# Four graph layers on one core: both attention passes fetch each edge tile once, into a ring that the steps read by register

## The chip, the cores and the metric

The kernel runs on one core of a Trainium2 chip, as one program in one launch. The metric is the device time of one execution in microseconds (us), lower is better; the median of the runs counts.

The engines go by the names of the profile: PE (TensorE), DVE (VectorE), ACT (ScalarE), POOL (GpSimd) and SP (SyncE). Each has its own stream of instructions, and they meet at semaphores. An engine's queue (DVEq, POOLq and so on in the rows) also runs small instructions of its own: register arithmetic (FUSED_REGOPS, ALU_OP), loads of registers from memory (TENSOR_LOAD), waits (EVENT_SEMAPHORE).

## The reference, cut to what matters

6250 nodes with 128 features each, 100,000 edges sorted by their target `dst`. Four layers follow one another, each with a residual and a layer norm: an attention layer, a second attention layer with four heads, an edge MLP, and two graph convolutions. The change touches the two attention layers:

```
# layer 0, one head
h = x @ W_att.T + b ;  logits = leaky(h[src] @ a_src + h[dst] @ a_dst)
e = exp(logits) ;  alpha = e / (segment_sum(e, dst)[dst] + 1e-9)
h_neigh = segment_sum(alpha * (x @ W1.T + b1)[src], dst)
...
# layer 1, four heads of 32
attn = sum(Q[dst] * K[src], -1) * SCALE + edge_attr @ We
attn = where(attn >= 0, attn, 0.2 * attn) ;  e = exp(attn - max(attn))
agg = segment_sum(V[src] * e / segment_sum(e, dst)[dst], dst)
```

So for every edge a row of a table (layer 0: features and score, layer 1: key and value) is gathered by `src`, weighted, and summed by `dst`.

## The kernel before, in words

**Tiles and steps.** The edges lie in 782 tiles of 128 (`ET`), the nodes in tiles of 128, of which 49 are used. Since the edges are sorted by `dst`, an edge tile meets one node tile, or several where the node changes inside it. A *step* is one pair of an edge tile and a node tile. There are at most 782 + 48, and 832 with padding (`STEPS`). Steps go in groups of four (`G`), 208 groups. Below, "a step" of a pass means one such group of four; a ring of four groups (`RING`) holds their buffers.

**What a pass does for each group of steps.** POOL gathers four times 128 rows of the table (`gather`, L716), one indirect DMA for each step, into the `ring` part of the tile `arena`. The indices for it stand in `idx_now`, which ACT copies there for the group (`place`, L710). An edge tile that belongs to two steps is gathered twice: 832 gathers a pass for 782 tiles. DVE waits for the gathers (`arrived`, L706).

In the first pass DVE then adds the gathered scores (L1011, column `D + 1` of the four rows), ACT takes the exponential and multiplies the rows with it into `wide` (L1096), PE sums by node with a one-hot matrix (L1132), and DVE adds the sums, three groups later, into `acc` at the node's place (L1028). The places are read from the table `step_node` by loads of four registers (`load_nodes`, L732). Between these, DVE sorts the edges by source for the third layer (`sorting`, L815): from the groups' code one or two operations of 128x512 follow each group's last instruction. SP writes tables of the third layer's steps to DRAM meanwhile (L1072 to L1075), and POOL looks up seven blocks of the sorted edges (L1062).

In the second pass DVE multiplies the query rows with the four key rows (L1530, one instruction for all four steps), sums them up by head (L1534), adds the bias, takes maxima with a turn through PE, and multiplies the value rows of the group before with their weights (`widen`, L1509, again one instruction for four). Then it loads the four node registers and makes the one-hot matrix for two groups later (`turned_hot`, L1515).

**What sets the order.** Every engine's code is written out by hand in its own order. The first pass is unrolled; the second runs in a loop over four groups (`edge_rounds`, L106), as POOL does in both. POOL waits for `placed` of its own group and for the gathers of two groups earlier, then issues four gathers.

**The third layer** (edge MLP) already fetches every edge tile once: its steps read a ring by slots that registers hold (L2049, L2054, L2055), and wait for a count of landed groups from a table (`rows_of`, L1885 to L1890) that POOL raises after it has waited for the gathers itself (`landed`, L1876).

**Before the passes** DVE and POOL work out which edge tile and node belong to each step (`put_i`, `keys_done`), gather the 7 x 128 steps' edges row by row (L432 to L435), and PE turns them. SP writes small tables (`step_node`, `step_slot`, `step_need`) to DRAM, four bytes at a time (L394 to L399), and then the table of the first pass (L406).

Of the kernel before, what the change touches and what calls it, by code (L numbers as in the profile page):

```python
# [24 lines left out]
P = 128  # L25
D = 128
# [13 lines left out]
COLS = SB * P  # L40
CG = 8
# [81 lines left out]
def build(nc, x, edge_i, edge_f, W_att_w, W_att_b, W1_w, W1_b, W2_w, W2_b, a_vec,  # L123
# [3 lines left out]
    with ctx:  # L127
# [25 lines left out]
        step2_need_dram = nc.dram_tensor("step2_need_dram", [COLS], I32, kind="Internal").ap()  # L153
        rel1_dram = nc.dram_tensor("rel1_dram", [COLS * P], BF16, kind="Internal").ap()
# [9 lines left out]
        look = arena[:, 0:NT * D].rearrange("p (t c) -> p t c", t=NT)  # L164
        hotT_f = arena[:, NT * D:NT * D + RING * G * P].rearrange("p (a e) -> p a e", a=RING)
# [95 lines left out]
        bias = tabf[:, 0:COLS * H].rearrange("p (h s) -> p s h", h=H)  # L261
        accf = acc[:, :, :].rearrange("p t c -> p (t c)")
        keys = accf[:, 0:ET]
        one_row = accf[:, ET:2 * ET]
        src_f = accf[:, 2 * ET:2 * ET + COLS]
# [18 lines left out]
        assert at[0] <= keep  # L284
# [24 lines left out]
        need_i = sb("need_i", [P, SB], I32)  # L309

# [27 lines left out]
        rel1_made, rel1_out = sem("rel1_made"), sem("rel1_out")  # L338
        rel1_b = junk[:, 1, :].bitcast(BF16)[:, 0:COLS].rearrange("p (b e) -> p b e", b=SB)
# [3 lines left out]
        with nc.Block() as block:  # L343
            @block.sync
            def _(sp):
                with nc.allow_non_contiguous_dma(reason="last dst of each tile, columns of biases"):
# [52 lines left out]
                    sp.dma_start(step_need_dram.rearrange("(b p) -> p b", p=P), need_i[:, :]).then_inc(slots_out, 16)  # L399
                sp.wait_ge(t0_padded, 1)  # L400
                for b in range(NB):
                    if b == EARLY + 1:
                        sp.wait_ge(rel1_made, 1)
                        sp.dma_start(rel1_dram.rearrange("(b p e) -> p b e", p=P, b=SB), rel1_b).then_inc(rel1_out, 16)
# [8 lines left out]
                sp.wait_ge(rel1_out, 16)  # L413

# [27 lines left out]
            def _(dve):  # L442
# [32 lines left out]
                v.tensor_copy(put_i[:, :, :].rearrange("p a b -> p (a b)")[:, 0:SB], small[:, 1, 0:SB]).then_inc(keys_done, 1)  # L475
                ch(v.tensor_sub(small[:, 2, 0:SB], part[:, :], small[:, 1, 0:SB]))
# [20 lines left out]
                for m in (4, 2, 1):  # L497
# [41 lines left out]
                                 bank[7][:, after:after + more * SPAN].rearrange("p (n r) -> p n r", r=SPAN)[:, :, 0:RUN]))  # L539
                left = COLS - LONE * SPAN  # L540
# [39 lines left out]
                last.then_inc(rows_ready, 1)  # L580

                for b in range(SB):
# [4 lines left out]
                    ch(v.tensor_copy(src_f[:, at], c0[:, 0:P]))  # L587
# [6 lines left out]
                ch.wait()  # L594
                ch(v.tensor_copy(src_i[:, :], src_f))
# [25 lines left out]
            def _(pe):  # L621
# [35 lines left out]
                def edge_rows(b):  # L657
# [5 lines left out]
                    t_.transpose(c0[:, 0:P], got_if[:, b, 0:P], ident[:, :])  # L663
# [42 lines left out]
        def arrived(eng, i, g):  # L706

            eng.wait_ge(gathered[g], 16 * G * (gcount[0] + i + 1))
# [79 lines left out]
        l0_placed, l0_logit, l0_wide, l0_sum, l0_v, l0_p = (  # L788
# [1852 lines left out]
```

## Time and profile before

| | |
|---|---|
| median of 3 runs | 5574.82 us (5574.68 to 5576.71) |
| span of the profiled execution, first to last instruction | 5571.4 us |
| what lies around the span, median less span | 3.4 us |
| busy share of the span: POOL, DVE, PE, ACT | 69%, 59%, 57%, 27% |
| indirect gathers: first pass, second pass, MLP, convolutions | 832, 832, 784, 1536 |

The profile has no time of its own for the profiled execution beside the span, so the median of the runs stands for it. A busy share is a mean over stages with different limits. How the two attention passes go is read from the rows of their own stretches: when the gathers start, where an engine sat idle in front of an instruction, and what ended that idle time.

### The profile page before, as it was taken

The page shows a single profiled execution, that of the slowest core. Times are in us where ns is not written, and L with a number is a line of the kernel's source. Part 1 is how long each engine was busy: PE and PEld are TensorE (multiplying, and loading weights), DVE is VectorE, ACT ScalarE, POOL GpSimd, SP SyncE. Part 2 cuts the span into 40 slices and gives each one's busy share as a digit, 9 for nine tenths or more (in the row PEclk, how much of TensorE's full clock was granted, in tenths as well). Part 3 has the DMA queues.
Part 4 walks back from the last instruction along what each step waited for, and adds up shares of the span by engine and source line. Part 5 has one row for each costly group of instructions (what it writes and reads, how often), then busy time and mean ns, then how long its engine had stood idle before and what let it go on. Part 6 is the DMA issues. An engine that isn't in the chain of part 4 may idle for free. (4 is left out here: it accounts for less than half of the span.)

```text
span 5571.4 us, 93317 instructions
## 1 busy us (share of the span) xinstructions
PE 3152.1 (57%) x17051; PEld 2747.3 (49%) x17052; DVE 3266.1 (59%) x11491; ACT 1489.6 (27%) x5614; POOL 3852.1 (69%) x4022
## 2 busy tenths in 40 slices
PE   4444444356666666679888899544444444444443
PEld 3333333345555555567777777333334343333332
DVE  6887777666777777754444444444444444444445
ACT  2333433335555555442212222300000000000001
POOL 3777777745777777547777774377777757777774
PEclk7555555567877888775555555755555565556665
DMA  5222222214444444312222221122222122222222
GB/s 124 54 53 53 53 53 57 47 47 129 131 131 131 131 131 132 97 49 54 53 53 56 53 53 28 50 56 55 54 53 53 53 64 55 55 55 54 53 53 58
DMA packets 229010, 386.31 MB, mean 69 GB/s; under 512 B 88795, under 2 KB 129080, under 8 KB 228684
## 3 DMA queue, kind: packets, MB, share of 16 engines
q0 software_dynamic: 141920, 294.25, 20.7%
q1 hardware_dynamic: 82924, 87.72, 5.3%
q14 instruction: 243, 1.99, 0.1%
q8 instruction: 83, 1.36, 0.1%
q10 hardware_dynamic: 3840, 0.99, 0.1%
HBM read 356.11 MB, written 26.56 MB: 69 GB/s over the span
## 5 line engine op out<-in xcount | busy, mean ns | idle before, releaser
L2328 POOL DMA_INDIRECT arena<-table_gcn,idx_now x1536 | 1456.9, 948 | 634.9 <-issue 419.0
L2423 PE MATMUL pair<-arena,hotf 128*128 x3328 | 756.1, 419 | 1109.3 <-POOLq L1881 1043.6
L2423 PEld LDWEIGHTS pair<-arena,hotf 128*128 128x128 f32 x3328 | 705.9, 322 | 1152.4 <-issue 1152.4
L2440 DVE TENSOR_SCALAR hotf<-iota,rel_now,ew_now 128x128 f32<-128x128 f32 x1664 | 443.7, 365 | 999.5 <-PE pair L2426 921.7
L725 POOL DMA_INDIRECT arena<-table_attention,idx_now x832 | 812.6, 977 | 275.2 <-issue 206.3
L725 POOL DMA_INDIRECT arena<-table_key_value,idx_now x832 | 787.2, 946 | 275.8 <-issue 220.5
L1916 POOL DMA_INDIRECT arena<-table_edge_mlp,idx_now x784 | 752.6, 960 | 261.2 <-issue 211.5
L1132 PE MATMUL pair<-wide,hotf 128*128 128x130 f32 x1664 | 427.3, 436 | 646.6 <-ACT wide L1096 646.6
L1132 PEld LDWEIGHTS pair<-wide,hotf 128*128 128x128 f32 x1664 | 365.7, 323 | 711.2 <-ACT wide L1096 711.2
L2361 ACT COPY idx_now<-src_t 128x8 int32<-128x8 int32 x192 | 35.9, 197 | 1573.6 <-PE pair L2426 1222.3
L1468 PE MATMUL pair<-wide,hotf 128*128 128x132 f32 x1664 | 317.0, 349 | 232.2 <-DVE acc L1498 232.2
L2055 DVE TENSOR_TENSOR hot<-pair,arena 128x64 f32<-128x64 f32 x832 | 133.4, 224 | 480.6 <-POOLq L1881 465.8
L1468 PEld LDWEIGHTS pair<-wide,hotf 128*128 128x128 f32 x1664 | 270.2, 243 | 271.7 <-issue 270.6
L2017 PE MATMUL pair<-wide,hotf 128*128 128x64 f32 x1664 | 370.5, 415 | 0.0
L2017 PEld LDWEIGHTS pair<-wide,hotf 128*128 128x128 f32 x1664 | 351.3, 321 | 6.4
L1459 PE MATMUL pair<-arena 128*128 x1664 | 309.1, 348 | 8.5 <-DVE arena L1515 8.5
L1459 PEld LDWEIGHTS pair<-arena 128*128 128x128 f32 x1664 | 295.1, 266 | 9.1 <-issue 8.9
L1411 ACT ACTIVATE junk<-iota,rel_now 128x128 f32<-128x128 f32 x832 | 265.7, 390 | 18.5 <-ACT idx_now L713 13.1
L1096 ACT ACTIVATE wide<-arena,small 128x129 f32<-128x129 f32 x832 | 267.0, 393 | 0.0
L1530 DVE TENSOR_TENSOR junk<-pair,arena 128x512 f32<-128x512 f32 x208 | 143.9, 692 | 204.5 <-DMA arena<-table_key_value,idx_now 204.5
L2450 DVE TENSOR_TENSOR acc<-acc,pair 128x1024 f32 x208 | 251.8, 1211 | 19.6 <-PE pair L2426 19.6
L1001 DVE SCALAR_TENSOR_TENSOR junk<-iota,rel_now,arena 128x128 f32<-128x128 f32 x832 | 257.1, 345 | 0.0
(386 smaller groups left out, 5681.5 us busy)
## 6 DMA issues: line engine op xcount, KB each, us to landing
arena<-table_gcn SPq DMA_DIRECT2D x1920, 0.5 KB
arena<-table_gcn ACTq DMA_DIRECT2D x1920, 0.5 KB
key<-rel_dram SPq DMA_DIRECT2D x104, 256.0 KB, 3.5
arena<-rel_dram SPq DMA_DIRECT2D x52, 512.0 KB
arena<-table_gcn,idx_now POOLq DMA_INDIRECT x1536
arena<-table_attention,idx_now POOLq DMA_INDIRECT x832
arena<-table_key_value,idx_now POOLq DMA_INDIRECT x832
arena<-table_edge_mlp,idx_now POOLq DMA_INDIRECT x784
```

Source lines behind the costliest of these rows:

```text
L725: q_.indirect_dma_start(ring[:, slot, 0:width], None, table, bass.IndirectOffsetOnAxis(ap=idx_now[:, slot:slot + 1].bitcast(U32), axis=0)) ...
L1001: last = v.scalar_tensor_tensor(out=junk[:, 0, u * P:(u + 1) * P], in0=iota[:, :], scalar=rel_now[:, g * G + u:g * G + u + 1], in1=dst_sco ...
L1096: last = s_.activation(wide[:, g, u, 0:D + 1], ring[:, g * G + u, 0:D + 1], ACT.Identity, scale=small[:, g, u:u + 1])
L1132: last = t_.matmul(l0_bank(k, u), hotf[:, g, u, :], wide[:, g, u, 0:D + 2], start=True, stop=True)
L1411: last = s_.activation(away[:, u * P:(u + 1) * P], iota[:, :], ACT.Abs, scale=-1.0, bias=rel_now[:, g * G + u:g * G + u + 1])
L1459: last = t_.matmul(QB[g % 2][:, u * P:(u + 1) * P], hotT_f[:, g, u * P:(u + 1) * P], flat(look[:, bass.ds(nodes[u], 1), :]), start=True, s ...
L1468: last = t_.matmul(bank[SUM + 2 * (g % 2) + u // 2][:, (u % 2) * AW:(u % 2 + 1) * AW], hotf[:, g, u, :], wide[:, g, u, :], start=True, sto ...
L1916: q_.indirect_dma_start(mlp_ring[:, slot * EH:(slot + 1) * EH], None, t2, bass.IndirectOffsetOnAxis(ap=idx_now[:, slot:slot + 1].bitcast(U ...
L2017: last = t_.matmul(window[:, bass.ds(offset * EH, EH)], hot8[:, g % 2, u, :], s2[:, g % 2, u * EH:(u + 1) * EH], start=False, stop=(u == C ...
L2328: q_.indirect_dma_start(conv_ring[:, slot * D:(slot + 1) * D], None, table, bass.IndirectOffsetOnAxis(ap=idx_now[:, slot:slot + 1].bitcast ...
L2423: t_.matmul(window[:, bass.ds(offset * D, D)], hot8[:, g % 2, u, :], conv_ring[:, bass.ds(slot * D, D)], start=False, stop=False)
L2440: last = v.tensor_scalar(out=hot8[:, g % 2, u, :], in0=iota[:, :], scalar1=rel_now[:, at], scalar2=ew_now[:, at], op0=ALU.is_equal, op1=AL ...
```

## The change

Both passes now walk over edge tiles on POOL and over steps on the other engines.

POOL fetches the 196 groups of four edge tiles in order, 784 gathers a pass, from the index table `src_i` itself, into `tile_ring` of 20 slots (5 groups, `SLOT_GROUPS`). Before it fetches group j it waits until the last group of steps that reads group j-5 is done (`free_at`, 16 registers loaded at a time). After its second gather it waits until group j-1 has landed, and raises a semaphore `landed` for the others (`tile_landed`).

The steps read the slots by registers. A table `walk` has for each group of steps four slots and the number of the tile group that must have landed, five words; DVE (and ACT in the first pass) loads them for the next group (`load_slots`). One instruction for four tiles becomes four with a register's address each: L1011 on DVE in the first pass, L1530 and L1509 on DVE in the second. ACT's four in the first pass get a register's address. `idx_now` and its copies on ACT go.

The tables are made before the first pass: some small DVE operations for the slots, two writes to DRAM by SP and two reads back, and the free times. `src_i` is copied from the turned tile rows, so that seven transposes and their copies go. In the first pass the lookups of the sorted edges stand ahead of POOL's group 188 of 196, where they stood ahead of group 196 of 208; POOL's loops are unrolled.

```diff
+TILE_GROUPS = -(-ET // G)
+SLOT_GROUPS = 5
+WALK = G + 1
+LOOKUP_AT = 188
...
+        tile_ring = arena[:, NT * 3 * D // 2 + (RING - SLOT_GROUPS) * G * 2 * D:NT * 3 * D // 2 + RING * G * 2 * D].rearrange("p (s d) -> p s d", s=SLOT_GROUPS * G)
...
+                    sp.wait_ge(walk_made, 1)
+                    sp.dma_start(walk_slot_dram.rearrange("(b p) -> p b", p=P), walk_slot_i[:, :]).then_inc(walk_out, 16)
+                    sp.dma_start(walk_need_dram.rearrange("(b p) -> p b", p=P), walk_need_i[:, :]).then_inc(walk_out, 16)
                 sp.wait_ge(t0_padded, 1)
                 for b in range(NB):
                     if b == EARLY + 1:
+                        sp.wait_ge(rows_ready, 1)
+                        sp.wait_ge(walk_out, 32)
...
+                            sp.dma_start(by_group[:, :, 0:G], walk_slot_dram[0:STEPS].rearrange("(one k u) -> one k u", one=1, u=G)).then_inc(walk_in, 16)
+                            sp.dma_start(by_group[:, :, G], walk_need_dram[0:STEPS].rearrange("(one k u) -> one k u", one=1, u=G)[:, :, G - 1]).then_inc(walk_in, 16)
...
-            for now, every in columns + ((idx_now, src_i),):
+            for now, every in columns:
...
-        def gather(pool, i, g, past, table, width, placed):
-            k = i * RING + g
-            pool.wait_ge(placed, k + 1)
-            if past >= 2:
-                j, h = later(i, g, -2)
-                pool.wait_ge(gathered[h], 16 * G * (gcount[0] + j + 1))
-            pool.sem_inc(rounds, 1)
+        def tile_landed(pool, j, landed):
+
+            pool.wait_ge(gathered[j % RING], 16 * G * (gcount[0] + j // RING + 1))
+            pool.sem_inc(landed, 1)
...
+        def gather(pool, j, table, width, landed, done, regs):
+
+            if j >= SLOT_GROUPS:
+                n = j - SLOT_GROUPS
+                *loaded, bounded = regs
+                if n % len(loaded) == 0:
+                    end = min(n + len(loaded), TILE_GROUPS - SLOT_GROUPS)
+                    pool.reg_load(loaded[0:end - n], free_at[:, n:end])
+                pool.reg_alu(bounded, loaded[n % len(loaded)], 0, ALU.max)
+                pool.wait_ge(done, pool.snap(bounded, min_val=0, max_val=GROUPS - 1) + 1)
+                pool.sem_inc(rounds, 1)
             for u in range(G):
-                slot = g * G + u
-                q_.indirect_dma_start(ring[:, slot, 0:width], None, table, bass.IndirectOffsetOnAxis(
-                    ap=idx_now[:, slot:slot + 1].bitcast(U32), axis=0)).then_inc(gathered[g], 16)
+                if u == G // 2 and j:
+                    tile_landed(pool, j - 1, landed)
+                t, slot = j * G + u, (j * G + u) % (SLOT_GROUPS * G)
+                q_.indirect_dma_start(tile_ring[:, slot, 0:width], None, table, bass.IndirectOffsetOnAxis(
+                    ap=src_i[:, t:t + 1].bitcast(U32), axis=0)).then_inc(gathered[j % RING], 16)
...
+        def load_slots(eng, regs, k, g):
+            eng.reg_load(regs[g % 2], walk[0:1, bass.ds(k * WALK, WALK)])
+
+        def row_of(eng, regs, g, u):
+
+            return bass.ds(eng.snap(regs[g % 2][u], min_val=0, max_val=SLOT_GROUPS * G - 1), 1)
+
+        def landed_for(eng, regs, bounded, g):
+
+            eng.reg_alu(bounded, regs[g % 2][G], 0, ALU.max)
+            return eng.snap(bounded, min_val=0, max_val=TILE_GROUPS - 1) + 1
...
-                    arrived(dve, i, g)
-                    ch.wait()
-                    ch(v.tensor_add(lg[:, g, 0, 0:G], ring[:, g * G:(g + 1) * G, D + 1], small[:, g, G:2 * G]))
+                    dve.wait_ge(l0_landed, landed_for(dve, slots, needed, g))
+                    ch.wait()
+                    for u in range(G):
+                        last = v.tensor_add(lg[:, g, 0, u:u + 1], tile_ring[:, row_of(dve, slots, g, u), D + 1], small[:, g, G + u:G + u + 1])
+                    ch(last)
...
-                    v.tensor_tensor(out=wide[:, g, :, 0:D].rearrange("p u (h d) -> p u h d", h=H),
-                                    in0=ring[:, g * G:(g + 1) * G, D:2 * D].rearrange("p u (h d) -> p u h d", h=H),
-                                    in1=wide[:, g, :, D:AW].unsqueeze(3).to_broadcast([P, G, H, HD]), op=ALU.mult).then_inc(l1_wide, 1)
+                    for u in range(G):
+                        last = v.tensor_tensor(out=wide[:, g, u, 0:D].rearrange("p (h d) -> p h d", h=H),
+                                               in0=tile_ring[:, row_of(dve, slots, g, u), D:2 * D].rearrange("p one (h d) -> p (one h) d", h=H),
+                                               in1=wide[:, g, u, D:AW].unsqueeze(2).to_broadcast([P, H, HD]), op=ALU.mult)
+                    last.then_inc(l1_wide, 1)
...
-                    ch(v.tensor_tensor(out=prod.rearrange("p (u d) -> p u d", u=G), in0=QB[g % 2][:, :].rearrange("p (u d) -> p u d", u=G),
-                                       in1=ring[:, g * G:(g + 1) * G, 0:D], op=ALU.mult))
+                    for u in range(G):
+                        at = slice(u * D, (u + 1) * D)
+                        last = v.tensor_tensor(out=prod[:, at], in0=QB[g % 2][:, at], in1=flat(tile_ring[:, row_of(dve, slots, g, u), 0:D]), op=ALU.mult)
+                    ch(last)
...
                     if past >= 2:
                         load_nodes(dve, regs, k - 2, g - 2)
+                    if left:
+                        load_slots(dve, slots, k + 1, g + 1)
                     if left > 1:
                         turned_hot(*later(i, g, 2))
```

The next two fences show DVE's instructions in the second pass, from the widening of the group before to the one-hot and the sums behind it; ISA is register arithmetic, TENSOR_LOAD a load of registers, in brackets stand the semaphores that an instruction waits for. First the kernel before:

```order
L1508 REGISTER_ALU
L1509 TENSOR_TENSOR wide<-arena,wide 128x4x128 [waits l1_prob]
L733 ISA
L733 TENSOR_LOAD step_node
L1514 ISA
L1515 TENSOR_SCALAR arena<-key,part 128x512 [waits l1_rel_in1]
L1498 ISA [waits l1_acc1]
```

The same place of the changed kernel, where the lines have other numbers (L1588 is the widening, L799 `load_nodes`, L783 `load_slots`, L787 `row_of`, L1595 `turned_hot`):

```order
L787 ISA [waits l1_prob]
L1588 TENSOR_TENSOR wide<-arena,wide 128x128
L787 ISA
L1588 TENSOR_TENSOR wide<-arena,wide 128x128
...
L799 ISA
L799 TENSOR_LOAD step_node
L783 ISA
L783 TENSOR_LOAD tab
L1595 TENSOR_SCALAR arena<-key,part 128x512 [waits l1_rel_in1]
L1576 ISA [waits l1_acc1]
```

One instruction has become four, each with register arithmetic ahead of it, and a second register load stands ahead of the one-hot.

In the first pass, DVE before the change, from the addition of the scores to the next group's one-hot (a group in which no sort operation stands; where one does, it follows the register load):

```order
L1011 TENSOR_TENSOR lg<-arena,small 128x4 [waits l0_vector,gathered3]
L1028 ISA [waits l0_acc2]
L1028 TENSOR_TENSOR acc<-acc,pair 128x130
L1014 SCALAR_TENSOR_TENSOR lg<-lg 128x4 [waits l0_vector]
L733 TENSOR_LOAD step_node
L736 ISA
L998 TENSOR_TENSOR hotf<-iota,rel_now 128x512 [waits l0_placed]
```

And after it, in a group with two sort operations (L893); L1081 is the addition, L791 bounds the number of the landed group, L1099 is the sum into `acc`, L1085 the leaky step:

```order
L791 ISA
L787 ISA [waits l0_vector,l0_landed]
L1081 TENSOR_TENSOR lg<-arena,small 128x1
L787 ISA
L1081 TENSOR_TENSOR lg<-arena,small 128x1
...
L1099 ISA [waits l0_acc2]
L1099 TENSOR_TENSOR acc<-acc,pair 128x130
L1085 SCALAR_TENSOR_TENSOR lg<-lg 128x4 [waits l0_vector]
L799 TENSOR_LOAD step_node
L783 TENSOR_LOAD tab
L893 TENSOR_TENSOR hotT<-hot 128x4x128 [waits sort_vector]
```

The addition stands four times with an address ahead of each, and again a second register load stands ahead of what follows.

POOL in the first pass before the change, in its loop over groups:

```order
L718 REGISTER_ALU
L725 DMA arena<-table_attention,idx_now 128x130 [waits l0_placed,gathered3]
L725 DMA arena<-table_attention,idx_now 128x130 x3
L718 REGISTER_ALU
L721 ISA [waits l0_placed]
L725 DMA arena<-table_attention,idx_now 128x130 [waits gathered0]
```

And after it, two groups of its unrolled row; L765 is the load of the free times, L773 a gather:

```order
L765 TENSOR_LOAD tab
L766 ISA
L773 DMA arena<-table_attention,src_i 128x130 [waits l0_wide]
L773 DMA arena<-table_attention,src_i 128x130
L773 DMA arena<-table_attention,src_i 128x130 [waits gathered0]
L773 DMA arena<-table_attention,src_i 128x130
L766 ISA
L773 DMA arena<-table_attention,src_i 128x130 [waits l0_wide]
```

The wait for ACT's indices is gone; a wait for ACT's last use of the slots stands ahead of the first gather, and a wait for the group before ahead of the third.

## Rows read from the trace of the kernel before

**Rows 1.** Gathers by source line: duration ns min/median/max, first and last start us, forms.

```profile
L725 POOL DMA_INDIRECT arena<-table_attention,idx_now x832: 938/944/1836, 101.9 to 1187.1; - x167
L725 POOL DMA_INDIRECT arena<-table_key_value,idx_now x832: 942/946/1436, 1293.7 to 2332.5; - x167
L1916 POOL DMA_INDIRECT arena<-table_edge_mlp,idx_now x784: 940/944/1473, 2436.9 to 3427.2; - x196
```

**Rows 2.** Source lines L1011, L1530; below each, idle time before it (us, times).

```profile
L1011 DVE TENSOR_TENSOR lg<-arena,small x208: 149/164/232, 108.4 to 1190.7; 128x4 f32<-128x4 f32 x104
...
  DMA arena<-table_attention,idx_now: 238.1, 198
...
L1530 DVE TENSOR_TENSOR junk<-pair,arena x208: 690/692/693, 1300.9 to 2336.5; 128x512 f32<-128x512 f32 x104
...
  DMA arena<-table_key_value,idx_now: 204.5, 208
```

**Rows 3.** Timeline of DVE, first pass, one step: start us, us, [idle before <-releaser].

```profile
704.79 0.16 DVE L1011 TENSOR_TENSOR lg<-arena,small 128x4 f32<-128x4 f32 x1 [0.72 <-DMA arena<-table_attention,idx_now]
704.91 0.29 DVE L1028 TENSOR_TENSOR acc<-acc,pair 128x130 f32 x1
705.12 0.16 DVE L1014 SCALAR_TENSOR_TENSOR lg<-lg 128x4 f32<-128x4 f32 x1
705.39 1.33 DVE L824 TENSOR_TENSOR hotT<-hot 128x512 f32<-128x512 f32 x2
...
709.72 0.22 DVE L1011 TENSOR_TENSOR lg<-arena,small 128x4 f32<-128x4 f32 x1 [0.69 <-DMA arena<-table_attention,idx_now]
```

**Rows 4.** The page's first part: busy us (share of the span) xinstructions.

```profile
PE 3152.1 (57%) x17051; PEld 2747.3 (49%) x17052; DVE 3266.1 (59%) x11491; ACT 1489.6 (27%) x5614; POOL 3852.1 (69%) x4022
```

**Rows 5.** Register instructions of DVE's queue by source line, columns as in rows 1.

```profile
L733 DVEq TENSOR_LOAD <-step_node x416: 337/346/602, 100.7 to 2345.4; - x139
L2049 DVEq TENSOR_LOAD <-tab x104: 596/604/614, 2442.7 to 3428.5; - x104
L1888 DVEq TENSOR_LOAD <-tab x104: 303/316/324, 2443.4 to 3429.2; - x104
L2054 DVEq FUSED_REGOPS  x832: 78/78/93, 2448.1 to 3432.7; - x167
L1889 DVEq FUSED_REGOPS  x104: 114/114/127, 2443.7 to 3429.6; - x104
```

**Rows 6.** Timeline of DVE, second pass, one step and the next one's begin.

```profile
1800.40 0.69 DVE L1530 TENSOR_TENSOR junk<-pair,arena 128x512 f32<-128x512 f32 x1 [0.86 <-DMA arena<-table_key_value,idx_now]
1801.01 0.16 DVE L1503 COPY neg_max<-small 128x4 f32 x1
...
1802.64 0.69 DVE L1509 TENSOR_TENSOR wide<-arena,wide 128x512 f32<-128x512 f32 x1
1803.27 0.51 DVE L1515 TENSOR_SCALAR arena<-key,part 128x512 f32<-128x512 bf16 x1
...
1804.33 0.15 DVE L1556 SCALAR_TENSOR_TENSOR small<-small 128x1 f32<-128x1 f32 x1
1805.39 0.69 DVE L1530 TENSOR_TENSOR junk<-pair,arena 128x512 f32<-128x512 f32 x1 [0.90 <-DMA arena<-table_key_value,idx_now]
```

**Rows 7.** Timeline of DVE in the MLP pass, around the register loads of one step.

```profile
2763.86 0.48 DVE L2075 MEMSET pair<- 128x512 f32 x1 [0.18 <-DVE acc L2072]
2764.26 0.41 DVE L2045 TENSOR_SCALAR hotT<-arena,part 128x1024 bf16<-128x1024 bf16 x1
2765.51 1.28 DVE L2055 TENSOR_TENSOR hot<-pair,arena 128x64 f32<-128x64 f32 x8 [0.83 <-issue]
```

**Rows 8.** Timeline of DVE before the passes: its longest wait there.

```profile
55.44 0.77 DVE L568 TENSOR_TENSOR arena<-pair,b 128x264 f32<-128x264 f32 x2 [17.39 <-DMA table_attention<-arena]
```

**Rows 9.** Source lines L1074, L1075, SP's table writes in the first pass: issue to landing.

```profile
DMA to landing us min/median/max: 10.1/10.1/10.1
...
DMA to landing us min/median/max: 11.4/11.4/11.4
```

More of the change, by code:

```diff
@@ L402, in _ @@
                     if b == EARLY + 1:
+                        sp.wait_ge(rows_ready, 1)
+                        sp.wait_ge(walk_out, 32)
+                        with nc.allow_non_contiguous_dma(reason="slots and need of each group of steps side by side"):
+                            by_group = walk.rearrange("one (k c) -> one k c", c=WALK)
+                            sp.dma_start(by_group[:, :, 0:G], walk_slot_dram[0:STEPS].rearrange("(one k u) -> one k u", one=1, u=G)).then_inc(walk_in, 16)
+                            sp.dma_start(by_group[:, :, G], walk_need_dram[0:STEPS].rearrange("(one k u) -> one k u", one=1, u=G)[:, :, G - 1]).then_inc(walk_in, 16)
                         sp.wait_ge(rel1_made, 1)
@@ L413, in _ @@
                 sp.wait_ge(rel1_out, 16)
+                sp.wait_ge(walk_in, 32)
             @block.gpsimd
@@ L580, in _ @@
                 last.then_inc(rows_ready, 1)
+                last_step = kv_row[:, 0:(TILE_GROUPS - SLOT_GROUPS) * G].rearrange("one (j u) -> one j u", u=G)[:, :, G - 1]
+                ch(v.tensor_copy(free_f, last_step))
+                ch.wait()
+                ch(v.tensor_scalar(out=free_at, in0=free_f, scalar1=2, scalar2=None, op0=ALU.logical_shift_right))
                 for b in range(SB):
@@ new lines, in slot_regs @@
+        def slot_regs(eng, name):
+            return [[eng.alloc_register(f"{name}{j}{c}") for c in range(WALK)] for j in range(2)]
+        def load_slots(eng, regs, k, g):
[5 more added lines that the diff above has]
+            return eng.snap(bounded, min_val=0, max_val=TILE_GROUPS - 1) + 1
@@ L1041, in _ @@
                 load_nodes(dve, regs, 0, 0)
+                load_slots(dve, slots, 0, 0)
                 unrolled(step_and_load)
@@ L1052, in _ @@
                 pool.wait_ge(t0_out[1], 16 * (NB // 2))
-                for g in range(RING):
-                    gather(pool, 0, g, g, t0, D + 2, l0_placed)
-                with pool.Fori(1, ITERS - 3) as i:
-                    for g in range(RING):
-                        gather(pool, i, g, RING, t0, D + 2, l0_placed)
+                regs = free_regs(pool, "l0_free")
+                for j in range(LOOKUP_AT):
+                    gather(pool, j, t0, D + 2, l0_landed, l0_wide, regs)
                 pool.wait_ge(sort_steps, 1)
@@ L1062, in _ @@
                     q_.indirect_dma_start(key[:, b * P:(b + 1) * P], None, sorted_dram, at).then_inc(sort_got, 16)
-                for k in range(LOOKED_UP, GROUPS):
-                    gather(pool, k // RING, k % RING, RING, t0, D + 2, l0_placed)
+                for j in range(LOOKUP_AT, TILE_GROUPS):
+                    gather(pool, j, t0, D + 2, l0_landed, l0_wide, regs)
             @block.sync
@@ L1369, in build @@
         (l1_placed, l1_away, l1_hot, l1_hotT, l1_q, l1_gm, l1_gmB, l1_neg, l1_p, l1_wide, l1_sum,
-         l1_v) = (sem(f"l1_{n}") for n in (
-             "placed", "away", "hot", "hotT", "query", "group_max", "group_max_spread", "neg_top", "prob", "wide", "sum", "vector"))
+         l1_v, l1_landed) = (sem(f"l1_{n}") for n in (
+             "placed", "away", "hot", "hotT", "query", "group_max", "group_max_spread", "neg_top", "prob", "wide", "sum", "vector", "landed"))
         l1_rel_in = [sem(f"l1_rel_in{n}") for n in range(2)]
@@ L1380, in _ @@
                 pool.wait_ge(t1_out[1], 16 * (NB // 2))
-                edge_rounds(pool, lambda i, g, past, left: gather(pool, i, g, past, t1, 2 * D, l1_placed))
+                regs = free_regs(pool, "l1_free")
+                for j in range(TILE_GROUPS):
+                    gather(pool, j, t1, 2 * D, l1_landed, l1_wide, regs)
             @block.sync
@@ L1563, in _ @@
                     turned_hot(0, g)
+                load_slots(dve, slots, 0, 0)
                 edge_rounds(dve, step)
```

62 lines of the change are left out of this document (46 added, 16 removed).

## The prediction

> **What bounds the kernel now.** The first attention pass runs from 101.9 us to about 1190 us and the second from 1293.7 to about 2336 us [rows 1]. I read the gathers first. In the second pass POOL starts 832 of them in 1038.8 us, one every 1.250 us; in the first one every 1.306 us, stretched in places. POOL is one long row of gathers in both.
>
> Next, who waits for them. DVE's first reading of gathered data in a step (L1011 in the first pass, L1530 in the second) waits for a gather's DMA in 198 and in 208 of 208 steps, 238.1 us and 204.5 us in sum [rows 2]. A step takes 5.003 us in the second pass ((2336.5-1300.9)/207) and 5.228 us in the first. So POOL sets the pace, by four gathers a step, and DVE follows with little room: 204.5/208 = 0.98 us a step in the second pass, 1.14 in the first, most often 0.7 [rows 2, 3]. All other engines are busy less than DVE over the whole span [rows 4]. The room on DVE is what the change may spend, so the forecast hangs on it.
>
> **What the change removes.** 48 gathers a pass. At the second pass's pace that is 48 x 1.25 = 60 us, and as much or slightly more in the first. A step then costs POOL 196 x 5.00 / 208 = 4.71 us. This is the gain if DVE keeps up with 4.71 us.
>
> **POOL's own additions cost nothing.** Each group now waits for its slots, and half way for the landing of the group before. The MLP pass already has POOL wait for landings between gathers, and starts one every (3427.2-2436.9)/783 = 1.265 us [rows 1], near the 1.250 without. The cover is the gathers already handed to POOL; without it a wait of some 0.3 us a group would cost 196 x 0.3 = 59 us a pass. The load of 16 free-times, once in 16 groups, lies under the same cover.
>
> **What the change adds on DVE in the second pass.** Without its idle time a step takes 5.00 - 0.98 = 4.02 us; some 0.13 us of the idle time are register work behind the step's last instruction that no gather can shorten (an estimate, from the 0.078 and 0.114 us of the register rows [rows 5]). I take 4.15. To this come:
> - The product in four pieces. One product holds DVE for 0.61 us (1800.40 to 1801.01, [rows 6]). A PSUM operation of 130 columns holds it for 0.21 us (704.91 to 705.12, [rows 3]); four of 128 take 0.80. Plus 0.19.
> - Ahead of the first piece the landing number is bounded (0.114 us, L1889 is of that form) and a slot becomes an address (0.078 us, L2054) [rows 5]. Plus 0.19.
> - From the widening to the next one-hot (L1509 to L1515) now 0.63 us pass [rows 6]; DVE's instruction queue does one load of four registers meanwhile, 0.346 us [rows 5]. In the change the widening is four pieces with an address each. L2055 is such work: eight pieces in 1.28 us, one every 0.15 [rows 7], so the last is handed over 0.45 us after the first. Only then come the two register loads, 0.346 us and a new one of five words, with 0.08 us ahead of each for its address (as L2054) and about 0.05 between register instructions (what the 0.15 leave). A load of one word takes 0.316 us, of four 0.346, of eight 0.604 [rows 5]; for five I take 0.41, on the line between four and eight, with 0.35 and 0.604 as bounds. 0.45 + (0.08+0.35) + (0.08+0.41) + 4 x 0.05 + 0.1 for handing over = 1.67 us. Plus 1.04.
>
> That DVE really stands still behind register loads is in the MLP pass: L2045 ends at 2764.67, and L2055 starts at 2765.51 after 0.83 us in which it waited for nothing but issue [rows 7]. Between them stand a load of eight and one of one word.
>
> Sum: 4.15 + 0.19 + 0.19 + 1.04 = 5.57 us a step. That is over POOL's 4.71 and over today's 5.00. So DVE becomes the bound and the pass grows by 207 x (5.57-5.003) = **117 us**. With 0.604 us for the load it is 207 x 0.76 = 157 us; with 0.35 it is 105.
>
> The Trainium skill (Perfetto Trace Analysis, section Optimizing Scalar/DVE Operations) gives a fixed overhead per DVE instruction, about 60 ns on SBUF and 125 ns on PSUM, and advises larger operations where the engine is full. By that alone three more products and three more widenings cost 0.56 us a step, an estimate from that page; the step would stand at 4.71, right at POOL's pace. The trace has the split product's overhead at 0.19/3 = 63 ns each, and the register work on top of it.
>
> **The first pass.** One addition of four columns becomes four of one, each with an address: three more at 0.15, plus 0.45. A load of five words stands between L1014 and the sort's operations, where the engine now idles about 0.1 us behind a load of four (705.12 + 0.16 to 705.39, [rows 3]): plus 0.46. The landing number: plus 0.11. Sum 1.02 us against a room of 0.7 in a step full of sorting. The pass has 1190.7-108.4 = 1082 us, less 238 idle = 844, plus 207 x 1.02 = 1055: 27 us less than now. Some steps near the end carry no sorting and will still wait for POOL; I take **-20 us**. Bounds: with 0.604 for the load +15, with less -60 (POOL's pace). What is late next: POOL, which waits for slots; its stretched gathers, the seven lookups and the slow table writes then lie under DVE's work.
>
> **Before the passes.** Two more tables are written by SP ahead of the table that DVE waits 17.39 us for [rows 8]. In the first pass two such writes together land in 11.4 us where the first of them took 10.1 [rows 9]: 1.3 us for a further one, so **+3 us** (0 to 10, if they queued in full). Seven transposes and seven copies fall away, some small DVE work is added where it waits anyway: nothing. ACT loses one copy of three a step and gains a register load; it is busy 27% [rows 4].
>
> **Sum.** The profiled span is 5571.4 us, the median 5574.8, so 3.4 us lie around it. 5574.8 + 117 - 20 + 3 = **5675 us**. 0.2% (11 us) is about what a measurement of this kernel can tell from no change.
>
> **Rivals.**
> - The change does what it says: DVE's queue runs ahead of the engine and the register work vanishes under it. For: in the second pass L1515 follows L1509 without idle time today [rows 6]. Against: the 0.83 us of [rows 7]. Then the second pass costs 4.15 + 0.19 + 0.17 (widening in pieces) = 4.51 a step, under 4.71; both passes fall to POOL's pace, 5574.8 - 60 - 60 + 3 = 5458 us. It decides where the additions stay below 4.71 - 4.15 = 0.56 us. By that page of the Trainium skill alone it would end here too, at 4.71.
> - The five words cost as much as eight, 0.604 us, since they cross a step of the load's cost: second pass +157, first +15, together 5574.8 + 157 + 15 + 3 = 5750 us. For: 0.316 to 0.346 to 0.604 is no straight line from one word.
> - Half of the register work is hidden: second pass 4.85 to 5.1 us a step, -32 to +20, first pass -40 to -20: 5506 to 5578 us.
> - POOL is held up by its landing wait, 59 us a pass, with DVE's work hidden: 5458 + 118 = 5576. Against: the MLP pass's pace [rows 1]. It shares the chance of the case before.
>
> **How the numbers follow.** Register work shows, load at 0.35 to 0.45 (5630 to 5710): 0.53. Load at 0.604 (5710 to 5790): 0.22. Half hidden or POOL held up (5506 to 5600): 0.11. All hidden (5440 to 5480): 0.14. The range 5550 to 5780 leaves out the hidden case, and of the others the ends; the likeliest case's own is 5630 to 5710. Slower by over 0.2%: 0.53 + 0.22 + 0.03 = 0.78. Within: 0.05. Faster: 0.14 + 0.03 = 0.17.
>
> **What would show it.** In the profile of the change: gathers 784 a pass; in the second pass no more DVE waits for a gather, DVE idle behind issue in front of `turned_hot`'s instruction by about 0.8 us a step, steps of 5.4 to 5.8 us; POOL with idle time that DVE's widening ends. In the first pass steps of 5.1 to 5.3 us while the sort runs. The register load of five words is seen directly. I am wrong if DVE still waits for gathers in the second pass, or if that idle time is below 0.3 us.

## The result and the profile after

The changed kernel takes 5959.8 us in the median (5951.4 to 5964.2, 4 runs) beside 5575.3 us before (5574.7 to 5576.7, 4 runs): 1.0688 times as long, 95% interval 1.0675 to 1.0701, or 384 us more. The forecast was 5675 us within 5550 to 5780. The direction was right; the time lies far above the range.

First where it went. These are the gathers of the changed kernel by source line, columns as in [rows 1]:

```profile
L773 POOL DMA_INDIRECT arena<-table_attention,src_i x784: 938/945/1872, 109.7 to 1291.1; - x196
L773 POOL DMA_INDIRECT arena<-table_key_value,src_i x784: 940/946/1192, 1404.3 to 2708.4; - x196
```

With [rows 1] and the spans, the stretches are, from the first and last start of the gathers (us):

```
                             before    after   difference   forecast
until the first gather        101.9    109.7      + 7.8        +3
gathers of the first pass    1085.2   1181.4      +96.2       -20
between the passes            106.6    113.2      + 6.6         0
gathers of the second pass   1038.8   1304.1     +265.3      +117
up to the MLP pass            104.4    118.2      +13.8         0
the rest                     3134.5   3131.7      - 2.8         0
span                         5571.4   5958.3     +386.9
```

Next, who waits. Two lines of DVE in the list by source line, with the idle time before them (us, times): the first readers of gathered data, which [rows 2] shows for before.

```profile
L1612 DVE TENSOR_TENSOR junk<-pair,arena x832: 278/281/293, 1411.9 to 2725.1; 128x128 f32<-128x128 f32 x167
...
  issue: 80.6, 200
  POOLq L752: 7.6, 8
...
L1081 DVE TENSOR_TENSOR lg<-arena,small x832: 158/160/231, 116.4 to 1302.0; 128x1 f32<-128x1 f32 x167
...
  POOLq L752: 10.6, 5
```

L752 is where POOL raises `landed`. The waits for data are gone: 7.6 and 10.6 us stand where 204.5 and 238.1 us stood. DVE is late now, and POOL waits for it. The waits of the second pass (engine, line, for what: us in total, times, longest):

```profile
POOL arena L773 <- DVE wide L1588: 362.8, 175, 8.1
...
DVE arena L1595 <- issue: 272.7, 206, 1.5
```

DVE's largest idle time stands ahead of the one-hot L1595, 1.32 us a step, and nothing but its own instruction queue ends it. The timeline of one step of the second pass (columns as in [rows 6]):

```profile
2000.09 0.88 DVE L1612 TENSOR_TENSOR junk<-pair,arena 128x128 f32<-128x128 f32 x4 [0.31 <-issue]
...
2001.22 0.68 DVE L1616 TENSOR_REDUCE lg<-junk 128x16 f32<-128x512 f32 x1
...
2002.57 0.90 DVE L1588 TENSOR_TENSOR wide<-arena,wide 128x128 f32<-128x128 f32 x4
2004.92 0.53 DVE L1595 TENSOR_SCALAR arena<-key,part 128x512 f32<-128x512 bf16 x1 [1.45 <-issue]
...
2006.00 0.15 DVE L1641 SCALAR_TENSOR_TENSOR small<-small 128x1 f32<-128x1 f32 x1
2006.46 0.29 DVE L1612 TENSOR_TENSOR junk<-pair,arena 128x128 f32<-128x128 f32 x1 [0.31 <-issue]
```

From widening to one-hot pass 2.35 us; before it was 0.63 [rows 6], and the forecast said 1.67. In this gap stand the two register loads. The new one is L783, five words; L799 is the old one, four words. The last five rows are L783 alone in five consecutive steps of the second pass:

```profile
L783 DVEq TENSOR_LOAD <-tab x416: 582/1187/1207, 109.8 to 2722.1; - x139
...
L783 DVEq TENSOR_LOAD <-tab x1: 587/587/587, 1991.0 to 1991.0; - x1
L783 DVEq TENSOR_LOAD <-tab x1: 1187/1187/1187, 1997.3 to 1997.3; - x1
L783 DVEq TENSOR_LOAD <-tab x1: 1189/1189/1189, 2003.7 to 2003.7; - x1
L783 DVEq TENSOR_LOAD <-tab x1: 1187/1187/1187, 2010.0 to 2010.0; - x1
L783 DVEq TENSOR_LOAD <-tab x1: 593/593/593, 2016.4 to 2016.4; - x1
```

So the load costs 1.19 us and not 0.41, nor the 0.604 of eight words in [rows 5]. Every fourth is half as long, and that is the clue: a row of the table is 20 bytes, so every fourth begins on a multiple of 16 bytes from the table's start. Mean: (3 x 1.187 + 0.59)/4 = 1.04 us.

The first pass shows the same behind its loads (DVE timeline, cf. [rows 3]); there 0.1 us stood ahead of the sort's operations before:

```profile
703.31 0.29 DVE L1099 TENSOR_TENSOR acc<-acc,pair 128x130 f32 x1
703.52 0.16 DVE L1085 SCALAR_TENSOR_TENSOR lg<-lg 128x4 f32<-128x4 f32 x1
704.99 1.29 DVE L893 TENSOR_TENSOR hotT<-hot 128x512 f32<-128x512 f32 x2 [1.32 <-issue]
```

### The profile page after: what moved, and what is told of

Its sections match the earlier page's. It is cut to its first block and busy times, and to the rows that moved or that the text cites. A ratio compares the mean times of both kernels' runs of the same rounds, so it can differ in the third digit from the quotient of the medians.

```text
span 5958.3 us, 99031 instructions
## 1 busy us (share of the span) xinstructions
PE 3257.4 (55%) x17044; PEld 2864.8 (48%) x17045; DVE 3485.8 (59%) x13374; ACT 1486.4 (25%) x5195; POOL 3769.4 (63%) x3926
## 5 line engine op out<-in xcount | busy, mean ns | idle before, releaser
L773 POOL DMA_INDIRECT arena<-table_key_value,src_i x784 | 742.4, 947 | 584.9 <-DVE wide L1588 362.8
L773 POOL DMA_INDIRECT arena<-table_attention,src_i x784 | 777.5, 992 | 405.7 <-issue 214.5
L1207 PEld LDWEIGHTS pair<-wide,hotf 128*128 128x128 f32 x1664 | 370.3, 327 | 809.3 <-ACT wide L1167 809.3
L1544 PE MATMUL pair<-wide,hotf 128*128 128x132 f32 x1664 | 380.4, 399 | 496.8 <-DVE acc L1576 496.5
L1544 PEld LDWEIGHTS pair<-wide,hotf 128*128 128x128 f32 x1664 | 326.5, 288 | 543.3 <-issue 541.5
L1535 PE MATMUL pair<-arena 128*128 x1664 | 363.3, 393 | 9.7 <-DVE arena L1595 9.7
L2103 PEld LDWEIGHTS pair<-wide,hotf 128*128 128x128 f32 x1664 | 352.9, 322 | 6.5
L1535 PEld LDWEIGHTS pair<-arena 128*128 128x128 f32 x1664 | 349.7, 309 | 10.6 <-issue 10.6
L1167 ACT ACTIVATE wide<-arena,small 128x129 f32 x832 | 267.5, 392 | 11.3 <-issue 0.3
L1595 DVE TENSOR_SCALAR arena<-key,part 128x512 f32<-128x512 bf16 x208 | 103.1, 496 | 275.6 <-issue 272.7
```

Of the source, the lines that this page charges most:

```text
L773: q_.indirect_dma_start(tile_ring[:, slot, 0:width], None, table, bass.IndirectOffsetOnAxis(ap=src_i[:, t:t + 1].bitcast(U32), axis=0)).th ...
L1167: last = s_.activation(wide[:, g, u, 0:D + 1], flat(tile_ring[:, row_of(act, slots, g, u), 0:D + 1]), ACT.Identity, scale=small[:, g, u:u ...
L1207: last = t_.matmul(l0_bank(k, u), hotf[:, g, u, :], wide[:, g, u, 0:D + 2], start=True, stop=True)
L1535: last = t_.matmul(QB[g % 2][:, u * P:(u + 1) * P], hotT_f[:, g, u * P:(u + 1) * P], flat(look[:, bass.ds(nodes[u], 1), :]), start=True, s ...
L1544: last = t_.matmul(bank[SUM + 2 * (g % 2) + u // 2][:, (u % 2) * AW:(u % 2 + 1) * AW], hotf[:, g, u, :], wide[:, g, u, :], start=True, sto ...
L2103: last = t_.matmul(window[:, bass.ds(offset * EH, EH)], hot8[:, g % 2, u, :], s2[:, g % 2, u * EH:(u + 1) * EH], start=False, stop=(u == C ...
```

## The experiments

**The theory (A)** from these rows: a register load that begins on a multiple of 16 bytes reads four words at once, any other reads word by word; these loads stand where DVE's queue has nothing left to hide them. **Rivals:** five words are too many wherever they start, or two engines hinder each other at the table (B); the split pieces and POOL's waits, not the loads, set the step (C). The stretches below are taken as in the table above, from each run's own gathers. A run with five words in rows of 32 bytes (e1) has no time: its table did not fit into the core's memory beside the other tiles.

**Four words a group (e2).** The landing number goes into the fourth slot's word.

```diff
-            eng.reg_load(regs[g % 2], walk[0:1, bass.ds(k * WALK, WALK)])
+            *slot, need = regs[g % 2]
+            eng.reg_load(slot, walk[0:1, bass.ds(k * G, G)])
+            eng.reg_alu(need, slot[G - 1], 5, ALU.logical_shift_right)
+            eng.reg_alu(slot[G - 1], slot[G - 1], 31, ALU.bitwise_and)
```

> The landing number is put into the fourth slot's word (times 32), so that a group of steps has 4 words (16 bytes), loaded at once and taken apart by two register operations. Theory A: the load takes about 0.35 us, the two operations some 0.12, so a step saves 1.04 - 0.47 = 0.57 us, 118 us a pass, and the time is about 5725 us. Theory B (contention at the table): the load stays over 0.8 us and the time over 5850. Theory C: loads short, time over 5900.

Measured: 5768.2 us, 1.0336 of before (1.0318 to 1.0353). The load takes 0.343 us, and 204 us of the span go: 93 in the first pass, 101 in the second. C falls, and of B the part on two engines, since ACT still reads the same table. That five words are too many wherever they start is not tested here; against it stand the loads of 0.59 us above, and the next run. The time is 43 us above the forecast, since each pass saved less than the 118 us said: widening to one-hot got shorter by 0.54 us a step, 1.04 less the load of 0.34 and 0.16 for the two operations with their gaps; in the first pass DVE waits for landings again (25.8 us, 10.6 in the changed kernel); and the median lies 12 us above the profiled run.

**The same, one word off (e5).** One edit against e2:

```diff
-        walk = tabf[0:1, COLS * H:COLS * H + STEPS].bitcast(I32)
+        walk = tabf[0:1, COLS * H + 1:COLS * H + 1 + STEPS].bitcast(I32)
```

> The run with four words a group (e2) once more, with the table begun one word (4 bytes) later and nothing else changed: as many words, as many loads, but none starts on a multiple of 16 bytes. Theory A (a load that starts there reads four words at once, any other reads word by word): each load goes from 0.34 us to about 0.97 (one word 0.316, five words 1.187, so 0.218 for each more), VectorE loses 0.63 us a step in both passes, 90 to 130 us each, and the time goes from 5768 to 5950 to 6000 us. Rival B (the number of words sets the load's time): the loads stay at 0.34 us and the time within 10 us of 5768.

Measured: 6016.2 us, 1.0778 (1.0760 to 1.0796). The load's row in e2:

```profile
L790 DVEq TENSOR_LOAD <-tab x416: 336/343/353, 112.2 to 2523.5; - x139
```

and in e5, where nothing but the start differs:

```profile
L790 DVEq TENSOR_LOAD <-tab x416: 958/965/982, 113.8 to 2778.4; - x139
```

Four bytes of offset cost 248 us. The forecast of 0.97 us a load, four single words, is met within 5 ns; the time is 16 us above its range. This shows the start address as the cause; the number of words is the same, so the number alone (B) falls too.

**The loads moved (e3), five words as in the changed kernel.** First pass: behind the one-hot. Second pass: behind the long sum, with four sets of registers.

```diff
                     v.tensor_tensor(out=hotf[:, g, :, :], **hots(g))
+                    if left:
+                        j, h = later(i, g, 1)
+                        load_nodes(dve, regs, j * RING + h, h)
+                        load_slots(dve, slots, j * RING + h, h)
                     add(0)
...
                     ch(v.tensor_reduce(out=lg[:, g, 0, :], in_=prod.rearrange("p (a d) -> p a d", d=HD), axis=AX.X, op=ALU.add))
+                    if left:
+                        load_slots(dve, slots, k + 1, g + 1)
                     add_step(1)
```

> The loads stay as in the changed kernel (5 words every 20 bytes) but VectorE issues them earlier: in the first pass right behind the one-hot (0.68 us), in the second right behind the long sum over products (0.68 us; the registers get four sets). Theory A (what counts is that the queue reads registers while the engine has nothing to do): the long operation hides some 0.6 us of each load, the idle time before the second pass's next one-hot (1.3 us a step) nearly goes and some 0.5 us comes up behind the sum; each pass gives back some 125 us, about 5710 us in all. Rival D (a register load waits until the engine has finished what stands before it, so that nothing can hide it): no gain, 5930 to 5980.

Measured: 5729.0 us, 1.0258 (1.0241 to 1.0275). The loads take 1.19 us as before. The second pass falls by 116 us to 1187.8, the first by 114 to 1067.3. The waits of DVE in the second pass, where the one-hot L1595 had 272.7 us:

```profile
DVE acc L1576 <- issue: 94.6, 151, 0.7
...
DVE arena L1595 <- issue: 18.4, 99, 0.3
```

What is left of the load comes up behind the sum, 0.63 us in 151 steps, as A said (it put some 0.5 us there; the time is 19 us above its 5710). Rival D falls: the queue reads registers while the engine works.

**e2's and e3's edits together (e4).**

> The edits of the two runs before together. Theory A: the second pass's loads (0.35 us and two register operations) are hidden whole behind the sum, so the step falls from 6.34 by the 1.27 us of idle time to about 5.07 us, 263 us in all; the first pass's two loads (0.35 us each) and the operations stand almost whole behind the one-hot, the step falls from 5.73 to POOL's 4.8 to 5.0 us, 150 to 190 us; the time is about 5525 us, under that of the kernel before (5575). Rival E (the split pieces and POOL's waits set the steps once the loads are hidden): 5600 to 5700.

Measured: 5625.5 us, 1.0073 (1.0056 to 1.0090). This is rival E's time. The first pass is at POOL's pace (1072.3 us), where DVE waits 139.1 us for landings. The second takes 1083.7 us and not 1050: its step is 5.2 us. There E's reason holds only in part: ahead of the product DVE waits 15.7 us for landings, but 81.4 us behind issue, for its own queue.

**The node numbers' register work later (e6), second pass.** Their addresses behind the split product, their load behind the next one-hot.

```diff
-                    add_step = back(*later(i, g, -3)) if past >= 3 else lambda u: None
                     dve.wait_ge(l1_landed, landed_for(dve, slots, needed, g))
...
                     ch(last)
+                    add_step = back(*later(i, g, -3)) if past >= 3 else lambda u: None
                     add_step(0)
...
-                    if past >= 2:
-                        load_nodes(dve, regs, k - 2, g - 2)
                     if left > 1:
                         turned_hot(*later(i, g, 2))
+                    if past >= 2:
+                        load_nodes(dve, regs, k - 2, g - 2)
```

> The run with four words and loads moved (e4, 5625 us), and in the second pass the register work on node numbers moved too: its four address operations (0.195 us) stand behind the split product where they stood ahead of it, and the load of the node numbers (0.35 us) behind the next one-hot where it stood ahead. Theory A (VectorE's queue still sets the second pass, step 5.15 us with 0.31 us of idle time ahead of the product and 0.1 to 0.2 ahead of the one-hot): the step falls by 0.2 to 0.3 us to POOL's own pace, 41 to 62 us in all, 5565 to 5585 us, the time of the kernel before. Rival E (POOL's wait for the slots or TensorE holds the step): 5610 to 5630.

Measured: 5597.3 us, 1.0034 (1.0024 to 1.0043); the second pass falls by 25 us to 1058.5, half of what was expected. Neither range holds the time.

**Landings waited for later (e9), and two small things more (e10).** e9 changes `if u == G // 2 and j:` to `if u == G - 1 and j:` in the gather. e10 also bounds the landing number at the load and computes the slots from a quotient.

> The run e6 (5597 us), and GpSimd waits for the landing of the tile group before last only ahead of the fourth gather of a group, not ahead of the third. Theory A: GpSimd's wait there (36 us in 32 waits in the second pass) goes, 10 to 30 us less where GpSimd sets the pace; where VectorE sets it the time stays: 5570 to 5597 us. Rival G (VectorE hears of each landing one gather, 1.25 us, later and falls behind): 5610 to 5650 us.

> As e9, and the bound on the landing number is worked out at the load (hidden) and not at the wait (0.12 us ahead of the product), and the slots come from a quotient, in 7 fewer preparing steps. Theory A: VectorE's step in the second pass falls by 0.05 to 0.1 us, 10 to 20 us, the preparation by some 2 us: 5555 to 5585 us, at or a little under the kernel before. Rival: VectorE's step stays at 5.0 us and the time at 5590 to 5600.

Measured: e9 5590.3 us, 1.0017 (1.0007 to 1.0026); e10 5576.9 us, 0.9998 (0.9989 to 1.0008). Both lie in theory A's ranges. So e10 has the time of before: 1061.1 us in the first pass (24 less than before), 1042.4 in the second (3.6 more), 7.8 more ahead of them and 7.8 more up to the MLP pass.

**The one-hot on ACT (e11), and the same in the kernel before (e12).**

```diff
-                    v.tensor_scalar(out=hotT_f[:, g, :], in0=rel1_rows[:, g // 2, g % 2 * G * P:(g % 2 + 1) * G * P], scalar1=part[:, 0:1],
-                                    scalar2=None, op0=ALU.is_equal).then_inc(l1_hotT, 1)
...
+                    s_.activation(hotT_f[:, g, :], rel1_rows[:, g // 2, g % 2 * G * P:(g % 2 + 1) * G * P], ACT.Abs, scale=-1.0,
+                                  bias=part[:, 0:1]).then_inc(l1_far, 1)
+                    act.wait_ge(l1_far, k + 1)
+                    s_.activation(hotT_f[:, g, :], hotT_f[:, g, :], ACT.Relu, scale=-1.0, bias=1.0).then_inc(l1_hotT, 1)
```

> The run e10 (5577 us), and in the second pass the one-hot of the spread edge rows (0.5 us on VectorE) is made by ScalarE in two operations (an absolute difference, then one minus it, cut at zero). Theory A (with one fetch a tile, VectorE's step of 4.95 us, not POOL, sets the second pass): VectorE's step falls by 0.4 us, below POOL's 4.71 us and what the gathers are stretched, so the pass falls from 1043 to 990 to 1015 us and the time to 5525 to 5550 us. Rival (ScalarE, with some 1.2 us more a step, keeps VectorE waiting for its weights, or POOL is already the bound): 5570 or more.

> The kernel before with the same one-hot on ScalarE and nothing else. Theory A (there POOL sets the second pass with 832 gathers, and VectorE waits 0.9 us a step): no change, 5570 to 5585 us. Rival (the one-hot on VectorE cost time there too): 5530 to 5560 us.

Measured beside before at 5593.5 us in these runs: e11 5574.7 us, 0.9968 (0.9958 to 0.9978), the first that beats it, by 0.3%; e12 5607.1 us, 1.0023 (1.0011 to 1.0034). Before itself is some 15 us slower in these runs than in the others. By its number e11 lies in the rival's range; against before it gains 0.3%, 17 us, on e10, where A expected 27 to 52. e12 lies above both of its ranges, 13.6 us above before. So the offload pays with single fetches and not without, as A said, but little: the second pass is 1026.6 us where 990 to 1015 were expected. The waits of DVE there show why:

```profile
DVE junk L1632 <- issue: 43.3, 159, 0.7
DVE acc L1602 <- issue: 43.1, 197, 0.3
DVE junk L1632 <- POOLq L761: 27.8, 34, 7.3
```

The load of the node numbers, which lay under the one-hot, comes up ahead of the addition L1602, 0.22 us a step. And DVE waits 27.8 us for landings (8.7 in e10): of the rival's two reasons POOL's pace shows in part, while DVE's waits for ACT's weights are 0.7 us.

**A load off the boundary in the kernel before (e7), and with split pieces (e8).** DVE reads its node numbers from a copy that begins one word late.

```diff
+        off_node = tabf[0:1, COLS * H + 1:COLS * H + 1 + STEPS].bitcast(I32)
...
-                        load_nodes(dve, regs, k - 2, g - 2)
+                        load_nodes(dve, regs, k - 2, g - 2, off_node)
```

> The kernel before, in which VectorE alone loads its four node numbers in both attention passes from a copy of their table that begins one word off a multiple of 16 bytes. Theory A: each load goes from 0.35 to 0.97 us, 0.62 us more a step; VectorE waited 0.9 us a step for the gathers in the second pass and 1.1 in the first, so all of it goes into that wait and the time stays at 5575 to 5590 us. Rival F (a longer register load costs its time wherever it stands): 0.62 us on 208 steps twice, about 5830 us.

> As e7, and the product, the widening and the first pass's add on VectorE in four pieces each (with fixed slots, no registers). Theory A: the second pass's step without waits is 4.15 + 0.62 + 0.19 + 0.20 = 5.16 us against POOL's 5.00, so 33 us more; the first pass adds 0.45 + 0.62 = 1.07 us against 1.15 of waiting, 0 to 20 us; 5605 to 5630 us. Rival (the pieces add nothing that counts): 5575 to 5590; rival F: over 5830.

Measured: e7 5598.6 us, 1.0039 (1.0028 to 1.0051); e8 5590.6 us, 1.0017 (1.0007 to 1.0027). The loads take 0.968 us in both. e7 lies 9 us above A's range, e8 14 us below A's and just above its rival's. Rival F's 5830 is far off: the cost goes into the wait for the gathers, which falls from 204.5 us [rows 2] to 106.2 in e7's second pass. Of e7's 20 us in the span 17 are in the second pass, where POOL's gathers themselves got longer. The two groups by line (busy us, mean ns), in the kernel before

```profile
L725 POOL DMA_INDIRECT arena<-table_key_value,idx_now x832 | 787.2, 946 | 275.8 <-issue 220.5 <-DMA arena<-table_key_value,idx_now 32.3 <-ACT idx_now L713 23.1
```

and in e7:

```profile
L727 POOL DMA_INDIRECT arena<-table_key_value,idx_now x832 | 803.4, 966 | 275.9 <-issue 219.6 <-DMA arena<-table_key_value,idx_now 33.5 <-ACT idx_now L715 22.8
```

In e8 the split pieces cost nothing beside e7: load and widening pieces overlap in part (0.62 us for both together from widening to one-hot, not 0.82), and the step without waits is some 4.97 us (with the forecast's estimate of 0.26 at its end), just under POOL's 5.00, not 5.16.

## Why the prediction was wrong

**The step that failed** is "for five I take 0.41, on the line between four and eight, with 0.35 and 0.604 as bounds". The mean is 1.04 us, 0.63 more, and outside both bounds. The loads of four and eight words used for the line come from tables with rows of 16 and 32 bytes; the new table's rows have 20, and no line of [rows 5] is such a load. The diff did show the 20 bytes, and the trace of before does hold such loads, which the prediction did not read: ACT loads row numbers for the convolutions in pieces whose starts and sizes the code gives (L2378 to L2381).

```profile
L2309 ACTq TENSOR_LOAD <-tab x270: 489/1309/2733, 3555.1 to 5335.1; - x135
```

Taken apart by their order, 30 of each, eleven words that begin on a multiple of 16 bytes take 1.38 us in the median, eleven that begin one word later 2.57, and five that begin three words later 1.31.

0.63 us on 207 steps is 130 us in each pass, 260 of the 287 us by which the profiled span exceeds the forecast's (5958.3 - 5671.6).

**The rest of the second pass's step**, as means over 192 steps (us), from the starts of the instructions:

```
                          before   forecast   after    e2 (load 0.343)
product to sum             0.94      1.13      1.15       1.15
sum to widening            1.30      1.30      1.38       1.38
widening to one-hot        0.61      1.67      2.23       1.69
one-hot to last            1.05      1.05      1.05       1.05
last to next product     (0.26)      0.45      0.56       0.60
step                     (4.15)      5.57      6.37       5.86
```

(In brackets: as taken in the forecast without the wait for gathers. The forecast's lines add up to 5.60, since it took 0.63 where the mean is 0.61.) The split product, the landing number and the chain of register work were sized right to within 0.1 us, and e2, whose load and two register operations of 0.045 us take 0.43 us, near the 0.41 forecast, meets the 1.67 us. Two terms were missing, 0.08 us ahead of the widening and 0.11 to 0.15 at the step's end, where every fourth step also has the loop's branch: some 40 us in all. The stretch of L1612 on DVE grew by 277.6 us ((2725.1 - 1411.9) - (2336.5 - 1300.9)) against 117. Of these 161 us the load makes 130 and the other lines some 45, less 15, by which the rest of the chain to the one-hot came out shorter than forecast.

**The first pass.** The additions were put at 1.02 us in a mean room of 1.14; with 0.63 more the room was gone. The forecast's own sum with the measured load, 844 + 207 x 1.65 = 1186 us, is what L1081 shows (1302.0 - 116.4 = 1185.6). That it fits to the microsecond is partly luck: the additions come to 1.55 us a step and not 1.65, and some 16 us of idle time are left. e2 brings it to 1088.1 us, e3 and e4 to 1067 and 1072: so the mechanism, DVE's room, was right and the same load was mis-sized.

**POOL's additions cost nothing:** nearly right. e9, which moves the landing wait, gains 11 us in the first pass and 2 in the second. **Before the passes:** +3 was 7.8, within its bounds of 0 to 10. Unforeseen were 20 us after the last gathers of both passes, where DVE, now behind, has more steps left to do: its last first reading starts 10.9 and 16.7 us after the last gather, where it was 3.6 and 4.0. Up to the MLP pass e4, e6 and e9 to e11 keep 112 to 113 of the 118 us.

**The rival "all hidden" (5458 us)** never came. e10 hides nearly all register work and stands at 5577. Its second pass is DVE's, not POOL's, at 5.0 us a step: DVE waits 8.7 us for landings there, POOL 47.8 us for the widening. In its first pass POOL sets the pace (it waits 4.6 us for slots) and fetches 48 tiles less, worth 60 us, but gained 24: a gather takes 1.021 us there in the mean, and took 0.977 before (800.7 us/784 and 812.6/832), which alone is 784 x 0.044 = 34 us.

## What to carry to other kernels

A register load is priced by where it begins as well as by its words: lay tables for it out in rows of 16 bytes, and pack a fifth number into the other four's words. Where a queue's register work cannot be made short, issue it right behind the engine's longest instruction, not ahead of the next one. And before spending a wait of DVE's, add up the whole step from start to start: what fits costs little (e7 and e8 lose 20 and 11 us of the 257 by which their loads are longer), what does not is paid on every step.

## What the runs showed of the hardware

Four words that begin on a multiple of 16 bytes take 0.343 us on DVE and the same four one word later 0.965 (e2, e5; 0.311 and 0.910 on ACT), five words 0.59 or 1.19. That a load off the boundary goes word by word fits these times (one word takes 0.316 [rows 5], and (1.187 - 0.316)/4 = 0.218 for each of three more makes 0.97), but no run shows the single reads. The Trainium skill (Runtime: NRT & Kernel Launch, section Instruction fetch mechanics) states about 200 ns for each register loaded, even in bulk, for the loads that the runtime puts in. The loads here, from tables on the core, come near it off the boundary, (1.187 - 0.965)/1 = 0.22 us for one word more; on it they do not, at 0.343/4 = 0.086 us a word.

POOL's gathers get longer in some runs, with as many rows fetched by each: 946 to 966 ns in e7's second pass, 977 to 1021 in e10's first. In e7 DVE is no busier than before, 79% of the second pass's gathers in both (837.9 us of 1056.5, 820.3 of 1039.8). All 52 gathers over 0.99 us in e7's second pass (before has 4) run beside the one-hot L1517, and a fifth of the others do; they hold the whole growth, 17 us. The Trainium skill (SBUF — State Buffer, section SBUF: two separate sides) has GpSimd locked out of a port it shares with VectorE during some VectorE operations, so that it cannot write descriptors; a lengthening beside one operation of DVE agrees with that. But in e12, without the one-hot on DVE, the mean is still 963 ns (801.1 us/832), and all 39 gathers over 0.99 us run beside the widening L1523, as a quarter of the others do. So which operations do it, and when, stays open.
